# Fewer waits on TensorE, and one row transform a strip instead of two, in the second pass of an attention and Fourier layer kernel

## The chip, the cores and the metric

The kernel runs on the 8 cores of one Trainium2 chip as one program. Each core takes half of one of the 4 images and does not talk to the others. The time is device microseconds (us) of the slowest core, one launch.

## The reference

An image is 512 x 512 pixels of 64 channels. Layer 0 is attention in windows of 8 x 8 pixels (64 tokens, 4 heads of 16), layer 1 a Fourier layer that keeps 32 x 17 modes. Both are added to their input, after a group norm with groups of two channels.

```python
# layer 0
x = x + _L0_conv_ref(_gn(x), modulator, w_qkv, b_qkv, w_proj, b_proj)
#   windows of 8x8 -> tokens + modulator -> q, k, v -> softmax(q k^T / 4) v -> projection
# layer 1
x = x + _L1_conv_ref(_gn(x), W_real, W_imag)
#   rfftn -> keep modes [:, :, r0:r0+32, :17] -> einsum("bimn,mnio->bomn") -> irfftn
```

## The kernel before

There are four passes. Pass 1 sums x and its squares for the first norm. Pass 2, by far the longest, does the whole attention of an image, and of its result takes the sums of squares for the second norm and the Fourier transform along the rows (the width). Pass 3 does the transform along the columns and mixes the modes, pass 4 transforms back, adds and stores.

**Strips and ticks.** Pass 2 goes over S = 64 strips of 8 image rows. A strip has NC = 8 chunks, and each chunk is worked on in several ticks one after the other, so that the engines overlap: in tick (s, c) TensorE makes the scores of chunk c-2 (`scores`), the values of chunk c-4 (`values`), turns two banks of shifted scores of chunk c-3 by products with the identity (`turn`, u = 0 and 1), projects one row out (`project_out`), and projects v and then q and k of chunk c (`project_v`, `project_qk`). Everything is float32. The order on every engine is the order in which the functions of its `tick` are called; engines meet through semaphores alone. TensorE's instruction stream is written out in full, without loops.

**Who follows whom.** Scores go to VectorE, which in `less_maximum` takes the largest of each row (L801) and subtracts it (L805), first for half 0 (banks 0 and 1 of `score_banks`), then for half 1 (banks 2 and 3). `turn` u = 1 writes into bank 0 of `score_banks`, so it waits for `shift_ok` of the next chunk's half 0. The turned scores go to ScalarE's exponentials (`probs`), then to `values`. ScalarE also spreads v (L714), moves q and k out of the projection banks (L724), and does the logarithm and its exponential for the division (L745, L748). GpSimd masks k (L876, `kh_ok`), folds (L890) and adds up squares.

**The row transform.** The rows of a strip are folded by GpSimd (`fold`, sum and difference of the two row halves, four groups of two rows each, `fold_ok`) into `folded`. `width_transform` on TensorE multiplies them by `fwd_w`, in tick 2 for rows 0 to 3 and in tick 6 for rows 4 to 7: 8 products each, of 128 columns, into `modes_out`, a part of bank 3 of `score_banks` that the scores leave free. ScalarE moves each result to `width_modes` (`move_modes`, L735, `y_ok`), and SyncE stores them to HBM in the strip's last step.

**Waits.** `wait_item(engine, semaphore, s, offset, per, n)` waits for the count that chunk or strip n of strip s + offset stands for. Several waits ahead of one product: the product carries one, and instructions of their own (EVENT_SEMAPHORE, line L93) carry the others, up to two each.

**Loads.** SyncE issues, in every second tick, once `project_qk` of that tick is done, a load of `x_t` (256 KB, L477) and one of `x` (256 KB, L482); from strip 32 on also a store of the finished rows (256 KB). Instructions of the engines come from HBM too, by queues of their own ("instruction").

Of the kernel before, what the change touches and what calls it, by code (L numbers as in the profile page):

```python
# [381 lines left out]
def pass2(nc, ext, x1, y1, stats1, sqsum, ones, xs, shared, early_w, v_diag, ones_diag, b_q, k, consts, late_consts,  # L382
# [20 lines left out]
    with ExitStack() as c:  # L403
# [12 lines left out]
        folded = sb("folded", [P, 2, PS, 2, C])  # L416
# [12 lines left out]
        modes_out = score_banks[:, 3 * 512 + 2 * P:3 * 512 + 3 * P]  # L429
# [44 lines left out]
        def _(sp):  # L474
# [15 lines left out]
            def body(s):  # L490
# [37 lines left out]
                if live(s, -3):  # L528

                    wait_item(sp, y_ok, s, -3, 2, 2)  # L530
                    slot = (s - 3) % 2
                    for eo, (row, count) in enumerate(MODE_ROWS):
                        for r in range(2):
                            part = 32 * (2 * eo + r)
                            sp.dma_start(y1v[image(s - 3, S), r, row:row + count],
                                         width_modes[part:part + count, slot].rearrange("k h (i c) -> k (h i) c", c=C))\
                                .then_inc(y_stored[slot], 16)
# [8 lines left out]
        def _(pe):  # L546
            def scores(s, t):
# [3 lines left out]
                wait_item(pe, kh_ok, s, -1, NC, t + 1)  # L551
                wait_item(pe, shift_ok, s, -1, 2 * NC, 2 * t)
                wait_item(pe, probs_ok[1], s, -1, NC, t - 1)
                wait_item(pe, qk_ok, s, -1, NC, t + 1)
# [12 lines left out]
            def width_transform(s, half):  # L567
# [3 lines left out]
                wait_item(pe, fold_ok, s, -3, NG, 2 * half + 2)  # L571
                wait_item(pe, y_ok, s, -3, 2, half)
                if not live(s, -1, 4 * half):
                    pe.wait_ge(shift_ok, 2 * NC * S)
                for a in range(2):
                    for eo in range(2):
                        for r in range(2):
                            o = 32 * (2 * eo + r)
                            rows = slice(4 * half + 2 * r, 4 * half + 2 * r + 2)
                            last = nc.tensor.matmul(modes_out[o:o + 32, :], fwd_w[:, eo, a, :], folded[:, eo, rows, a, :],  # L580
# [3 lines left out]
            def values(s, t):  # L584
# [4 lines left out]
                for u in range(UN):  # L589
                    wait_item(pe, probs_ok[u], s, -1, NC, t + 1)  # L590
                wait_item(pe, vd_ok, s, -1, NC, t + 1)
# [17 lines left out]
            def turn(s, t, u):  # L609
# [3 lines left out]
                if u == 0:  # L613
                    wait_item(pe, probs_ok[0], s, -1, NC, t)
                    wait_item(pe, shift_ok, s, -1, 2 * NC, 2 * t + 1)
                else:
                    wait_item(pe, shift_ok, s, -1, 2 * NC, 2 * t + (3 if live(s, -1, t + 1) else 2))
                    wait_item(pe, probs_ok[1], s, -1, NC, t)
# [8 lines left out]
            def project_out(s, c):  # L627
# [7 lines left out]
                wait_item(pe, x1_ok, s, off, PS, r)  # L635
                wait_item(pe, heads_ok, s, off, NC, NC)
# [5 lines left out]
            def project_v(s, c):  # L642
# [3 lines left out]
                wait_item(pe, qk_ok, s, -1, NC, c)  # L646
                wait_item(pe, vd_ok, s, -1, NC, c)
# [21 lines left out]
            def tick(s, c):  # L669
                scores(s, c - 2)  # L670
                if c in (2, 6):
                    width_transform(s, c // 4)
# [18 lines left out]
            pe.wait_ge(y_ok, 2 * S)  # L691
# [7 lines left out]
        def _(act):  # L699
# [27 lines left out]
            def move_modes(s, half):  # L727
# [3 lines left out]
                wait_item(act, y_ps, s, -3, 2, half + 1)  # L731
                slot = (s - 3) % 2
                if half == 0 and s >= 5:
                    act.wait_ge(y_stored[slot], (s - 3) // 2 * 64)
                nc.scalar.activation(width_modes[:, slot, half], modes_out, ACT.Copy).then_inc(y_ok, 1)  # L735
# [33 lines left out]
            def tick(s, c):  # L769
                spread_v(s, c - 1)  # L770
                if c in (2, 6):
                    move_modes(s, c // 4)
# [18 lines left out]
        def _(dve):  # L791
            def less_maximum(s, c, half):
# [4 lines left out]
                if half == 1 and c in (2, 6) and live(s, -3):  # L797
                    wait_item(dve, y_ok, s, -3, 2, c // 4 + 1)
# [69 lines left out]
        def _(pool):  # L868
# [11 lines left out]
            def fold(s, c):  # L880
# [5 lines left out]
                wait_item(pool, y_ps, s, off - 1, 2, g // 2 + 1)  # L886
                rows = slice(2 * g, 2 * g + 2)
                side = lambda a: xs[:, (s + off) % RING, rows, :, a, :].rearrange("p r i c -> p (r i) c")
                for eo, op in enumerate((ALU.add, ALU.subtract)):
                    last = nc.gpsimd.tensor_tensor(folded[:, eo, rows].rearrange("p r i c -> p (r i) c"), side(0), side(1), op)  # L890
# [412 lines left out]
```

## Time and profile before

| what | value |
|---|---|
| median of 3 runs | 2805.47 us (2796.02 to 2957.79) |
| profiled execution | 2813.04 us, span of its slowest core 2811.3 us |
| spans of the 8 cores | 2772.7 to 2811.3 us |
| busy shares of the span | TensorE 92%, ScalarE 75%, VectorE 73%, GpSimd 56% |
| granted TensorE clock from 500 to 2500 us | 1.00 (2.4 GHz) |

A busy TensorE share counts a product from its start to a modelled end, so neighbouring products overlap and short waits between them do not show as idle time. PE is TensorE's products, PEld its weight loads, PEldq its sequencer, DVE is VectorE, ACT ScalarE, POOL GpSimd. "issue" as the releaser of a wait means that the profile knows of nothing the engine waited for. A float32 product has two PE records and two PEld records; one of `turn` has one of each.

### The profile page before, as it was taken

What the parts mean: (1) busy time and instruction counts of PE and PEld (TensorE: products, weight loads), DVE (VectorE), ACT (ScalarE), POOL (GpSimd) and SP (SyncE); (2) the same over time, 40 slices, a digit from 0 to 9 for tenths busy, and PEclk for the clock granted to TensorE, in tenths of its full rate; (3) what the DMA queues carried; (4) which work ended last, traced back from release to release, by engine and by line L of the source; (5) the groups of instructions that cost most, each with busy time, mean ns of one, the idle gap of its engine ahead of it and who ended that gap; (6) DMA issues with size and microseconds to landing.
All of it is one profiled execution on the core that took longest, in us unless ns stands there. A gap on an engine that the chain in (4) does not pass through costs nothing. (4 is left out here: it accounts for less than half of the span.)

```text
span 2811.3 us, 151198 instructions; the slowest of 8 cores (2772.7 to 2811.3 us)
## 1 busy us (share of the span) xinstructions
PE 2576.7 (92%) x63982; PEld 1818.8 (65%) x63982; DVE 2054.8 (73%) x3384; ACT 2103.8 (75%) x5095; POOL 1564.8 (56%) x2058
## 2 busy tenths in 40 slices
PE   7888989999999999999999999999989899897983
PEld 1115667777777777777776766767667677675851
DVE  8996778777777877778787777777777677771362
ACT  5666788888888888888888888888878788781210
POOL 0004667676676766767676666766666566662000
PEclk9998999999999999999999999999999999996765
DMA  9994332222222222222233333333333333215799
GB/s 319 335 329 111 92 90 68 64 67 65 66 66 66 66 66 66 67 65 72 60 93 91 93 94 88 96 91 93 91 83 96 84 95 93 77 45 190 255 336 336
DMA packets 135854, 331.37 MB, mean 118 GB/s; under 512 B 33620, under 2 KB 34516, under 8 KB 118808
## 3 DMA queue, kind: packets, MB, share of 16 engines
q1 hardware_dynamic: 135192, 321.69, 38.8%
q8 instruction: 519, 8.50, 1.3%
q14 instruction: 143, 1.17, 0.2%
HBM read 254.26 MB, written 67.37 MB: 114 GB/s over the span
## 5 line engine op out<-in xcount | busy, mean ns | idle before, releaser
L801 DVE TENSOR_REDUCE peak<-score_banks 128x8 f32<-128x512 f32 x1024 | 701.3, 685 | 192.0 <-PE score_banks L561 188.8
L876 POOL TENSOR_SCALAR k_heads<-qk_sb,b_q,head_mask 128x256 f32<-128x256 f32 x1024 | 557.4, 554 | 396.1 <-ACT qk_sb L724 396.1
L805 DVE TENSOR_TENSOR shifted<-score_banks,peak 128x512 f32<-128x512 f32 x1024 | 707.7, 691 | 35.1
L714 ACT ACTIVATE v_diag<-proj_banks 64x128 f32<-64x128 f32 x2048 | 555.2, 271 | 236.4 <-PE proj_banks L665 180.8
L890 POOL TENSOR_TENSOR folded<-xs 128x256 f32<-128x256 f32 x512 | 362.6, 729 | 309.1 <-DVE xs L835 309.1
L835 DVE TENSOR_TENSOR xs<-proj_banks,xs 128x256 f32<-128x256 f32 x512 | 217.0, 424 | 306.2 <-PE proj_banks L665 293.3
L911 POOL TENSOR_TENSOR shared<-shared,mod_cur 128x512 f32<-128x512 f32 x256 | 326.5, 1276 | 196.6 <-DVE w_qk L849 196.6
L596 PE MATMUL value_bank<-probs,v_diag 128*32 128x64 f32 x16384 | 357.7, 222 | 58.5 <-issue 56.8
L561 PE MATMUL score_banks<-k_heads,qk_sb 32*64 32x128 f32 x16384 | 376.8, 282 | 36.3 <-issue 34.3
L902 POOL TENSOR_TENSOR sum_sq<-sum_sq,sq 128x512 f32<-128x512 f32 x256 | 327.5, 1279 | 72.0 <-ACT sq L766 70.8
L596 PEld LDWEIGHTS value_bank<-probs,v_diag 128*32 128x32 f32 x16384 | 273.1, 109 | 140.5 <-issue 138.0
L724 ACT ACTIVATE qk_sb<-proj_banks,b_q 128x512 f32<-128x512 f32 x512 | 351.1, 686 | 9.6
L622 PEld LDWEIGHTS turn_bank<-ident,shifted 128*128 128x128 f32 x2048 | 215.2, 140 | 217.2 <-issue 217.0
L605 PE MATMUL value_bank<-probs,ones_diag 128*32 128x256 f32 x4096 | 335.3, 380 | 8.0 <-issue 7.5
L622 PE MATMUL turn_bank<-ident,shifted 128*128 128x128 f32 x2048 | 337.9, 287 | 4.5 <-issue 4.2
L756 ACT ACTIVATE probs<-score_banks 128x512 f32<-128x512 f32 x512 | 300.0, 586 | 41.7 <-PE score_banks L622 39.3
L561 PEld LDWEIGHTS score_banks<-k_heads,qk_sb 32*64 32x64 f32 x16384 | 241.3, 131 | 137.1 <-issue 133.6
L622 PE MATMUL score_banks<-ident,shifted 128*128 128x128 f32 x2048 | 324.9, 281 | 1.2 <-issue 0.6
L639 PE MATMUL proj_banks<-w_out,heads 128*128 128x128 f32 x2048 | 318.7, 279 | 4.2 <-DVE xs L835 4.2
L665 PE MATMUL proj_banks<-shared,w_qk 64*64 64x128 f32 x8192 | 320.8, 271 | 1.2 <-issue 1.1
L756 ACT ACTIVATE probs<-turn_bank 128x512 f32<-128x512 f32 x512 | 302.1, 590 | 0.0
L639 PEld LDWEIGHTS proj_banks<-w_out,heads 128*128 128x128 f32 x2048 | 272.7, 194 | 9.1 <-DVE xs L835 6.0
(130 smaller groups left out, 2920.0 us busy)
## 6 DMA issues: line engine op xcount, KB each, us to landing
p_x<-in_x SPq DMA_DIRECT2D x64, 1024.0 KB, 7.5
shared<-in_x_t SPq DMA_DIRECT2D x256, 256.0 KB, 3.4
xs<-in_x SPq DMA_DIRECT2D x256, 256.0 KB, 3.8
x<-xs SPq DMA_DIRECT2D x112, 256.0 KB, 4.1
room<-in_w_mix SPq DMA_DIRECT2D x6, 2176.0 KB, 16.9
shared<-x SPq DMA_DIRECT2D x8, 1024.0 KB, 20.2
early_w<-x SPq DMA_DIRECT2D x8, 1024.0 KB, 16.8
room<-x SPq DMA_DIRECT2D x8, 1024.0 KB, 16.0
```

Source lines behind the costliest of these rows:

```text
L561: last = nc.tensor.matmul(score_banks[to:to + 64, o:o + P], qk_sb[rows, t % 4, ab, 0, twin, :], k_heads[rows, t % 4, ab, twin].rearrange(" ...
L596: nc.tensor.matmul(value_bank[o:o + 32, pair * N:pair * N + N], v_diag[:, t % NC, ab, pair % 2, pair // 2, g].rearrange("p h k -> p (h k)" ...
L605: last = nc.tensor.matmul(value_bank[o:o + 32, CH * N:2 * CH * N], ones_diag[:].rearrange("p h k -> p (h k)"), every, start=True, stop=True)
L622: last = nc.tensor.transpose((turn_bank, score_banks)[u][:, o:o + P], shifted[:, t % 2, u, g, twin].rearrange("p h n -> p (h n)"), ident[:])
L639: last = nc.tensor.matmul(heads_out[:, i], tok, w_out[:], start=True, stop=True)
L714: last = nc.scalar.activation(dst[:, :, :, h, :], src, ACT.Copy)
L724: nc.scalar.activation(qk_sb[:, t % 4].rearrange("p o i w n -> p o (i w n)"), qk_out, ACT.Identity, bias=b_q[:, 0:1]).then_inc(qk_ok, 1)
L756: nc.scalar.activation(probs[:, t % 2, u].rearrange("p w g a n -> p (w g a n)"), score_banks[:, 0:512] if u else turn_bank[:], ACT.Exp).th ...
L801: nc.vector.tensor_reduce(peak[:, t % 2, half], rows, axis=AX.X, op=ALU.max).then_inc(peak_ok, 1)
L805: nc.vector.tensor_tensor(shifted[:, t % 2, half].rearrange("p g w h n -> p g (w h) n"), rows, peak[:, t % 2, half].unsqueeze(3).to_broadc ...
L876: last = nc.gpsimd.tensor_scalar(k_heads[:, c % 4, :, :, h, :], qk_sb[:, c % 4, :, 1], b_q[:, 1:2], head_mask[:, h:h + 1], ALU.add, ALU.mult)
L890: last = nc.gpsimd.tensor_tensor(folded[:, eo, rows].rearrange("p r i c -> p (r i) c"), side(0), side(1), op)
```

## The change

On TensorE, waits are left out where an earlier wait of the same stream covers them: `scores` no longer waits for `qk_ok`, `values` keeps `heads_ok` and `probs_ok[0]`, `turn` u = 0 waits for nothing and u = 1 for `shift_ok` alone, `project_out` drops `x1_ok` and `heads_ok`, `project_v` keeps `xt_sum` (all but in the first and last ticks). The row transform is done once a strip, in tick 6, as 8 products of 256 columns; `folded` has its axes in another order so that each product's operand is one pattern, `modes_out` is twice as wide, and `move_modes`, the wait of `less_maximum` and those on `y_ps` and `y_ok` follow.

```diff
@@ setup
-        folded = sb("folded", [P, 2, PS, 2, C])
+        folded = sb("folded", [P, 2, 2, PS, C])
-        modes_out = score_banks[:, 3 * 512 + 2 * P:3 * 512 + 3 * P]
+        modes_out = score_banks[:, 3 * 512 + 2 * P:3 * 512 + 4 * P]
@@ SyncE
-                    wait_item(sp, y_ok, s, -3, 2, 2)
+                    wait_item(sp, y_ok, s, -3, 1, 1)
@@ TensorE, scores
-                wait_item(pe, kh_ok, s, -1, NC, t + 1)
                 wait_item(pe, shift_ok, s, -1, 2 * NC, 2 * t)
                 wait_item(pe, probs_ok[1], s, -1, NC, t - 1)
-                wait_item(pe, qk_ok, s, -1, NC, t + 1)
+                wait_item(pe, kh_ok, s, -1, NC, t + 1)
@@ width_transform
-                wait_item(pe, fold_ok, s, -3, NG, 2 * half + 2)
-                wait_item(pe, y_ok, s, -3, 2, half)
-                if not live(s, -1, 4 * half):
+                wait_item(pe, y_ok, s, -3, 1, 0)
+                wait_item(pe, fold_ok, s, -3, NG, NG)
+                if not live(s, -1, 4):
                     pe.wait_ge(shift_ok, 2 * NC * S)
...
-                            rows = slice(4 * half + 2 * r, 4 * half + 2 * r + 2)
-                            last = nc.tensor.matmul(modes_out[o:o + 32, :], fwd_w[:, eo, a, :], folded[:, eo, rows, a, :],
+                            rows = folded[:, eo, a].rearrange("p (h r e) c -> p h r (e c)", h=2, r=2)[:, :, r]
+                            last = nc.tensor.matmul(modes_out[o:o + 32, :], fwd_w[:, eo, a, :], rows,
@@ values
-                for u in range(UN):
-                    wait_item(pe, probs_ok[u], s, -1, NC, t + 1)
-                wait_item(pe, vd_ok, s, -1, NC, t + 1)
+                wait_item(pe, probs_ok[0], s, -1, NC, t + 1)
+                if not live(s, -1, t + 2):
+                    wait_item(pe, probs_ok[1], s, -1, NC, t + 1)
+                if not live(s, -1, t + 3):
+                    wait_item(pe, vd_ok, s, -1, NC, t + 1)
@@ turn
-                if u == 0:
-                    wait_item(pe, probs_ok[0], s, -1, NC, t)
+                later = live(s, -1, t + 1)
+                if u == 1:
+                    wait_item(pe, shift_ok, s, -1, 2 * NC, 2 * t + (3 if later else 2))
+                elif not later:
                     wait_item(pe, shift_ok, s, -1, 2 * NC, 2 * t + 1)
-                else:
-                    wait_item(pe, shift_ok, s, -1, 2 * NC, 2 * t + (3 if live(s, -1, t + 1) else 2))
-                    wait_item(pe, probs_ok[1], s, -1, NC, t)
@@ project_out
-                wait_item(pe, x1_ok, s, off, PS, r)
-                wait_item(pe, heads_ok, s, off, NC, NC)
+                if not live(s, -1, c - 2):
+                    wait_item(pe, x1_ok, s, off, PS, r)
+                if not live(s, -1, c - 4):
+                    wait_item(pe, heads_ok, s, off, NC, NC)
@@ project_v
-                wait_item(pe, qk_ok, s, -1, NC, c)
-                wait_item(pe, vd_ok, s, -1, NC, c)
+                if not live(s, ended(c)[0]):
+                    wait_item(pe, qk_ok, s, -1, NC, c)
+                    wait_item(pe, vd_ok, s, -1, NC, c)
@@ TensorE, tick
-                if c in (2, 6):
-                    width_transform(s, c // 4)
+                if c == 6:
+                    width_transform(s)
@@ ScalarE, move_modes
-                nc.scalar.activation(width_modes[:, slot, half], modes_out, ACT.Copy).then_inc(y_ok, 1)
+                nc.scalar.activation(width_modes[:, slot].rearrange("p h n -> p (h n)"), modes_out, ACT.Copy).then_inc(y_ok, 1)
@@ VectorE, less_maximum
-                if half == 1 and c in (2, 6) and live(s, -3):
-                    wait_item(dve, y_ok, s, -3, 2, c // 4 + 1)
+                if half == 1 and c == 6 and live(s, -3):
+                    wait_item(dve, y_ok, s, -3, 1, 1)
@@ GpSimd, fold
-                wait_item(pool, y_ps, s, off - 1, 2, g // 2 + 1)
+                wait_item(pool, y_ps, s, off - 1, 1, 1)
```

On TensorE, in the middle of pass 2, a tick with the row transform reads before as follows (L561 is `scores`, L580 the transform, L596 and L605 `values`, L622 `turn`, L639 `project_out`; `score_banks`, `value_bank`, `turn_bank` and `proj_banks` are PSUM; the names in brackets are the semaphores of the waits).

```order
L561 MATMUL score_banks<-k_heads,qk_sb 64x128 [waits probs_ok1,qk_ok,shift_ok,kh_ok]
L561 MATMUL score_banks<-k_heads,qk_sb 64x128 x15
L580 MATMUL score_banks<-folded,fwd_w 32x128 [waits y_ok,fold_ok]
L580 MATMUL score_banks<-folded,fwd_w 32x128 x7
L596 MATMUL value_bank<-probs,v_diag 32x64 [waits probs_ok1,vd_ok,probs_ok0,heads_ok]
L596 MATMUL value_bank<-probs,v_diag 32x64 x15
L605 MATMUL value_bank<-probs,ones_diag 32x256 x4
L622 MATMUL turn_bank<-ident,shifted 128x128 [waits shift_ok,probs_ok0]
L622 MATMUL turn_bank<-ident,shifted 128x128 x3
L622 MATMUL score_banks<-ident,shifted 128x128 [waits probs_ok1,shift_ok]
L622 MATMUL score_banks<-ident,shifted 128x128 x3
L639 MATMUL proj_banks<-w_out,heads 128x128 [waits x1_ok,heads_ok,vd_ok,qk_ok]
```

The same stretch of TensorE in tick 6 of the changed kernel; its lines are numbered anew.

```order
L560 MATMUL score_banks<-k_heads,qk_sb 64x128 [waits kh_ok,probs_ok1,shift_ok]
L560 MATMUL score_banks<-k_heads,qk_sb 64x128 x15
L579 MATMUL score_banks<-folded,fwd_w 32x256 [waits fold_ok,y_ok]
L579 MATMUL score_banks<-folded,fwd_w 32x256 x7
L597 MATMUL value_bank<-probs,v_diag 32x64 [waits probs_ok0,heads_ok]
L597 MATMUL value_bank<-probs,v_diag 32x64 x15
L606 MATMUL value_bank<-probs,ones_diag 32x256 x4
L622 MATMUL turn_bank<-ident,shifted 128x128 x4
L622 MATMUL score_banks<-ident,shifted 128x128 [waits shift_ok]
L622 MATMUL score_banks<-ident,shifted 128x128 x3
L641 MATMUL proj_banks<-w_out,heads 128x128 [waits vd_ok,qk_ok]
```

No product changed its place; the brackets are shorter, the transform's products are twice as wide, and the one of tick 2 is gone.

On ScalarE, the move of the transform's result stands before between the spreading of v (L714) and the move of q and k (L724), with 128 columns, in ticks 2 and 6.

```order
L714 ACTIVATE v_diag<-proj_banks 64x2x4x16 [waits value_ps,x1_ok,qk_ps]
L714 ACTIVATE v_diag<-proj_banks 64x2x4x16 x3
L735 ACTIVATE width_modes<-score_banks 128x128 [waits y_ps]
L724 ACTIVATE qk_sb<-proj_banks,b_q 128x512 [waits score_ps,kh_ok,qk_ps]
L745 ACTIVATE log_sum<-value_bank 128x256 [waits heads_ok,inv_ok,value_ps]
```

In the changed kernel, tick 6:

```order
L717 ACTIVATE v_diag<-proj_banks 64x2x4x16 [waits value_ps,x1_ok,qk_ps]
L717 ACTIVATE v_diag<-proj_banks 64x2x4x16 x3
L738 ACTIVATE width_modes<-score_banks 128x256 [waits y_ps,y_stored0]
L727 ACTIVATE qk_sb<-proj_banks,b_q 128x512 [waits score_ps,kh_ok,qk_ps]
L748 ACTIVATE log_sum<-value_bank 128x256 [waits heads_ok,inv_ok,value_ps]
```

The move keeps its place between the same two neighbours, is twice as wide, and stands there once a strip.

## Rows read from the trace of the kernel before

**Rows 1.** The profile's page: busy time and instructions, and the queue of TensorE's instructions

```profile
PE 2576.7 (92%) x63982; PEld 1818.8 (65%) x63982; DVE 2054.8 (73%) x3384; ACT 2103.8 (75%) x5095; POOL 1564.8 (56%) x2058
...
q8 instruction: 519, 8.50, 1.3%
```

**Rows 2.** TensorE in two stretches of pass 2: us, busy (records), clock, DMA share, GB/s

```profile
500.00:1500.00 1000.00, 968.62 (x27304) 1.00 0.26 68
1500.00:2400.00 900.00, 844.81 (x23459) 1.00 0.35 91
```

**Rows 3.** Timeline of TensorE, two ticks without a hole: start us, us, operation, records

```profile
1094.44 0.69 PE L561 MATMUL score_banks<-k_heads,qk_sb 32*64 32x128 f32 x32
1095.06 0.65 PE L596 MATMUL value_bank<-probs,v_diag 128*32 128x64 f32 x32
1095.53 0.61 PE L605 MATMUL value_bank<-probs,ones_diag 128*32 128x256 f32 x8
1096.08 0.66 PE L622 MATMUL turn_bank<-ident,shifted 128*128 128x128 f32 x4
1096.71 0.66 PE L622 MATMUL score_banks<-ident,shifted 128*128 128x128 f32 x4
1097.20 0.61 PE L639 MATMUL proj_banks<-w_out,heads 128*128 128x128 f32 x4
...
1098.58 0.69 PE L561 MATMUL score_banks<-k_heads,qk_sb 32*64 32x128 f32 x32
1099.20 0.65 PE L580 MATMUL score_banks<-folded,fwd_w 128*32 128x128 f32 x16
1099.66 0.63 PE L596 MATMUL value_bank<-probs,v_diag 128*32 128x64 f32 x32
...
1100.65 0.66 PE L622 MATMUL turn_bank<-ident,shifted 128*128 128x128 f32 x4
1101.14 0.60 PE L622 MATMUL score_banks<-ident,shifted 128*128 128x128 f32 x4
...
1102.95 0.36 PE L561 MATMUL score_banks<-k_heads,qk_sb 32*64 32x128 f32 x8
```

**Rows 4.** Timeline of TensorE, a tick with a hole in `values`

```profile
1207.55 0.42 PE L596 MATMUL value_bank<-probs,v_diag 128*32 128x64 f32 x14
1208.45 0.44 PE L596 MATMUL value_bank<-probs,v_diag 128*32 128x64 f32 x17 [0.48 <-issue]
```

**Rows 5.** Windows cut at the holes at 1208.3, 1218.0 and 1227.4 us: PE, PEld, DVE, ACT, POOL

```profile
1208.30:1218.00 9.70, 8.65 (x247) 6.58 (x247) 7.46 (x14) 8.33 (x22) 6.76 (x9) 1.00 0.21 58
1218.00:1227.40 9.40, 8.82 (x247) 6.82 (x246) 6.66 (x13) 7.62 (x20) 5.82 (x9) 1.00 0.21 59
```

**Rows 6.** Line L93, the waits that are instructions of TensorE's sequencer: ns min/median/max

```profile
L93 PEldq EVENT_SEMAPHORE  x4713: 51/51/2530, 222.0 to 2548.5; - x197
```

**Rows 7.** DMA from 1208 to 1218.4 us: rate in 40 slices of 0.26 us; instruction packets

```profile
GB/s 0 0 0 0 0 0 0 0 0 63 0 0 0 0 0 0 0 0 126 165 205 102 197 268 284 236 221 189 95 24 0 0 0 0 0 0 0 0 0 0
...
q8 instruction: 2, 0.03, 1.4%
```

**Rows 8.** Who waited for whom, 500 to 2400 us: us in total, times, longest us

```profile
PEld score_banks L622 <- DVE shifted L805: 45.3, 217, 0.3
PE value_bank L596 <- issue: 45.9, 65, 2.2
...
PE score_banks L561 <- issue: 26.6, 32, 2.1
```

**Rows 9.** Timeline of ScalarE and VectorE in the transform's tick of Rows 3

```profile
1099.22 1.12 ACT L714 ACTIVATE v_diag<-proj_banks 64x128 f32<-64x128 f32 x4
...
1100.37 0.28 ACT L735 ACTIVATE width_modes<-score_banks 128x128 f32<-128x128 f32 x1
...
1100.71 0.68 DVE L801 TENSOR_REDUCE peak<-score_banks 128x8 f32<-128x512 f32 x1
1101.11 0.39 ACT L745 ACTIVATE log_sum<-value_bank 128x256 f32<-128x256 f32 x1
```

More of the change, by code:

```diff
@@ L565, in scores, with width_transform @@
                 last.then_inc(score_ps, 1)
-            def width_transform(s, half):
+            def width_transform(s):
                 if not live(s, -3):
                     return
-                wait_item(pe, fold_ok, s, -3, NG, 2 * half + 2)
-                wait_item(pe, y_ok, s, -3, 2, half)
-                if not live(s, -1, 4 * half):
+                wait_item(pe, y_ok, s, -3, 1, 0)
+                wait_item(pe, fold_ok, s, -3, NG, NG)
+                if not live(s, -1, 4):
                     pe.wait_ge(shift_ok, 2 * NC * S)
@@ L690, in _ @@
             pe.wait_ge(sum_ok, NG * S)
-            pe.wait_ge(y_ok, 2 * S)
+            pe.wait_ge(y_ok, S)
             for k in range(GRP):
@@ L725, in move_qk, with move_modes @@
                                      bias=b_q[:, 0:1]).then_inc(qk_ok, 1)
-            def move_modes(s, half):
+            def move_modes(s):
                 if not live(s, -3):
                     return
-                wait_item(act, y_ps, s, -3, 2, half + 1)
                 slot = (s - 3) % 2
-                if half == 0 and s >= 5:
+                if s >= 5:
                     act.wait_ge(y_stored[slot], (s - 3) // 2 * 64)
-                nc.scalar.activation(width_modes[:, slot, half], modes_out, ACT.Copy).then_inc(y_ok, 1)
+                wait_item(act, y_ps, s, -3, 1, 1)
+                nc.scalar.activation(width_modes[:, slot].rearrange("p h n -> p (h n)"), modes_out, ACT.Copy).then_inc(y_ok, 1)
             def inverse_sums(s, t):
@@ L770, in tick @@
                 spread_v(s, c - 1)
-                if c in (2, 6):
-                    move_modes(s, c // 4)
+                if c == 6:
+                    move_modes(s)
                 move_qk(s, c - 1)
@@ L885, in fold @@
                 wait_item(pool, x1_ok, s, off, PS, 2 * g + 2)
-                wait_item(pool, y_ps, s, off - 1, 2, g // 2 + 1)
+                wait_item(pool, y_ps, s, off - 1, 1, 1)
                 rows = slice(2 * g, 2 * g + 2)
-                side = lambda a: xs[:, (s + off) % RING, rows, :, a, :].rearrange("p r i c -> p (r i) c")
+                side = lambda a: xs[:, (s + off) % RING, rows, :, a, :]
                 for eo, op in enumerate((ALU.add, ALU.subtract)):
-                    last = nc.gpsimd.tensor_tensor(folded[:, eo, rows].rearrange("p r i c -> p (r i) c"), side(0), side(1), op)
+                    last = nc.gpsimd.tensor_tensor(folded[:, eo, :, rows].rearrange("p i r c -> p r i c"), side(0), side(1), op)
                 last.then_inc(fold_ok, 1)
```

## The prediction, made before the changed kernel ran

> **What bounds the kernel now.** I read the page first: TensorE is busy 92% of the span, the other engines 56% to 75% [rows 1], and its waits of pass 2 run from 222.0 to 2548.5 us [rows 6], so pass 2 is 2326 of 2811 us and TensorE is the engine to follow.
>
> Next I want the time of a strip. By the code a tick has 54 float32 products (16 scores, 20 values, 2 out, 8 v, 8 q and k) with two PE records each and 8 of `turn` with one, 116 records; a strip has 8 ticks and 16 transform products, 928 + 32 = 960 records. From 500 to 1500 us that makes 27304 / 960 = 28.4 strips of 35.16 us, and from 1500 to 2400 us, where rows are also stored, 23459 / 960 = 24.4 strips of 36.83 us [rows 2].
>
> Then I look in the timeline for what a strip would take if nothing went wrong. In the stretch of [rows 3] a tick lasts 4.14 us (scores at 1094.44, the next at 1098.58) and one with a transform 4.37 us (to 1102.95). A strip is then 6 x 4.14 + 2 x 4.37 = 33.58 us. So 1.58 us a strip are lost in the first half and 3.25 us in the second: 32 x 1.58 + 32 x 3.25 = 155 us in all.
>
> Two things are to be seen in these rows. First, the tick without a transform is not TensorE's own time: take the transform's 0.46 us (1099.20 to 1099.66) out of 4.37 and 3.91 is left, 0.23 less than 4.14. It sits at `turn` u = 1, which starts 0.63 us after u = 0 without a transform and 0.49 us with one [rows 3]; its weight load waits for VectorE's subtraction, 217 times [rows 8]. Second, the lost time is in holes like the one of [rows 4]: 14 records of `values`, 0.48 us of nothing, 17 more. No semaphore stands inside a group, and the releaser is "issue". The windows cut at such holes tell what it is: 247 products and 247 weight loads [rows 5], and with 4713 wait instructions in 512 ticks [rows 6], 9.2 a tick, some 18 of those: 512 instructions. The page has 519 packets of instructions with 8.50 MB, 16.4 KB each, and (2 x 63982 + 4713) / 519 = 256 [rows 1, 6]. TensorE's instructions come in blocks of 256, and a hole opens where a block is late. [Rows 7] shows why: the first block of that stretch comes alone, in the 10th slice; the second comes in the 29th, at the end of the burst of loads, 5 us after the first, while TensorE works through a block in 33.58 / 7.79 = 4.31 us (7.79 blocks a strip, below). The loads come every second tick, about every second block.
>
> **The row transform.** Two groups of 8 products of 128 columns cost 2 x 0.46 = 0.92 us. One group of 8 with 256 columns streams as many columns and saves one change of group. No row has that shape; the bounds are 0.92 us (nothing saved) and about 0.86, twice the 0.43 that 0.46 would be without a change. I take 0.89. But tick 2 loses its cover: without the transform it waits for VectorE as the other ticks do, 4.14 instead of 4.37, and tick 6 becomes 3.91 + 0.89 = 4.80. A strip without holes goes from 33.58 to 7 x 4.14 + 4.80 = 33.78 us, 0.20 us more; over 64 strips **+13 us**.
>
> ScalarE moves 256 columns at once: 0.39 us as its logarithm of the same shape, against 2 x 0.28 [rows 9], 0.17 us a strip less, beside TensorE. Does it wait? The transform ends 0.62 + 0.89 + 0.18 (the last product's tail, 0.64 - 0.46) = 1.69 us after the scores' start; ScalarE reaches that move 1.79 us after it (1100.37 - 1098.58) [rows 3, 9]: it does not, by 0.1 us. Its move ends near 2.2 us, and VectorE, which reached half 1 at 2.13 us (1100.71), waits 0.1 us once a strip, with a quarter of its time idle: nothing. If that cover is gone, see the slower case. GpSimd's folds keep their elements in other steps; it is 56% busy, and I count nothing.
>
> **The waits.** By the order, the brackets of a tick hold 19 names before and 9 after (3, 2, 0, 1, 2, 1). One rides on the product and two share an instruction, so 9 wait instructions become 3. None of those taken away held TensorE up: the only semaphore in [rows 8] is VectorE's, and it stays. What of the instructions themselves? At 51 ns [rows 6], 6 x 512 of them are 157 us if they lie on the path, and nothing if the sequencer does them ahead. The scores' group is 0.62 us long both ahead of `values`, with two wait instructions (1094.44 to 1095.06), and ahead of the transform, with one (1098.58 to 1099.20) [rows 3]. That says nothing, and I take **0**; 157 us stay as the far bound.
>
> **The blocks.** A strip is 2 x 960 + 9.2 x 8 = 1994 instructions before, 7.79 blocks. It loses 48 waits, 8 products of 4 instructions and one wait of the transform: 1913, or 7.47 blocks, 4.1% fewer. TensorE now works 33.78 / 7.47 = 4.52 us on a block instead of 4.31, so each late block is late by 0.21 us less. In 1900 us there are 97 holes in `values` and `scores` alone, of 0.75 us idle on average [rows 8]; idle time leaves out the tail of the products ahead, about 0.25 us, so these cost about 97 of the 28.4 x 1.58 + 24.4 x 3.25 = 124 us lost there. The other 27 us are shorter ones, say 50 to 60. So 97 + 55 = 152 holes lose 0.21 us each, 32 us, over the whole pass (x 1.2) 38 us; 4% fewer blocks are another 5 us, and a sequencer with fewer waits to do gets a little further ahead of the array, another 5 us by guess. **-48 us**, between 0 and -155.
>
> The sum is 13 - 48 = -35 us on the profiled execution's 2813 us (its span is 2811.3). That execution is 0.3% above the median of the three runs, and I take the same step from the median: 2805.5 - 35 = **2771 us**, 1.2% faster. A measurement of this kernel can tell about 2% from no change.
>
> **Rivals.**
> A: the time goes with the blocks. If the chain of fetches (ask, load, use, ask again) set the pace everywhere, pass 2 would shrink by 4.1%: 2326 x 0.041 = 94 us, 2711 us. For it: the two stretches of [rows 5] are 4.85 and 4.7 us a block, longer than the array needs. Against it: in [rows 3] the array runs whole ticks at 4.31 us a block with no hole.
> B: the blocks give nothing. A load burst may delay its block by whatever it did, and the holes move elsewhere in the tick; then only the lost cover counts, 2805.5 + 13 = 2818 us. For it: the loads are as many as before and meet a block as often. Against it: 0.21 us more slack a block is arithmetic. The Trainium skill (Runtime: NRT & Kernel Launch, Instruction fetch mechanics) says that crossing a block's boundary is mostly hidden. By that rule there would be no holes to shorten and the result would be this one; the holes of [rows 4, 5], 512 instructions apart, speak against it here.
> C: the wait instructions are on the path after all, 157 us less and 13 more: 2661 us. Against it: the equal 0.62 us above.
> D, slower: the wide transform holds up ScalarE. It has 0.1 us of cover; if a hole or the wider group puts its end later than ScalarE's arrival, ScalarE stands ahead of the move of q and k, VectorE stands ahead of half 1, and the next scores wait for both. It decides from 0.9 us a strip (64 x 0.9 = 58 us, and 13): 2876 us. Against it: ScalarE idles a quarter of the time, and tick 6 is 0.43 us longer.
>
> **How the numbers follow.** The forecast (2750 to 2795) has 0.55, A 0.22, B 0.15, C 0.03, D 0.05. The range goes from A to B, 2711 to 2818, and leaves out C and D, 0.08. Faster by over 2% (under 2749) are A, C and the lowest 0.03 of the forecast: 0.28. Slower by over 2% is D: 0.05. Within 2%: 0.67.
>
> **What would show it.** In the changed kernel's profile: some 500 instruction packets instead of 519; ticks of 4.14 us without a hole, and 4.80 us with the transform; `turn` u = 1 waiting for VectorE in 7 ticks of 8; wait instructions near 3 a tick; holes still 512 or 256 instructions apart, shorter and fewer; ScalarE's move of the modes without a wait ahead of it. Strips of 34.8 us in the first half and 36.1 in the second would bear out the sum. I am wrong if ticks without a hole get shorter than 4.14 us (then the waits did cost), if the holes keep their length, or if ScalarE waits for `y_ps` by more than 0.5 us.

## The result, and the profile after

The changed kernel takes 2723.3 us (median of 6 runs, beside 2802.5 us of the kernel before on the same chip): a ratio of 0.971 with a 95% interval of 0.968 to 0.973, 2.9% faster. In some executions one die is granted a lower clock and the kernel takes some per cent longer; the ratios, and the times of the experiments below, leave those out. The forecast was 2771 us, 1.2% faster, with a range of 2711 to 2818 us; the time lies inside the range, the gain is more than twice the forecast. The profiled execution took 2724.1 us with a span of 2722.3, 89 us less than before. The page, as in [rows 1]:

```profile
PE 2559.4 (94%) x62958; PEld 1783.1 (65%) x62958; DVE 2057.5 (76%) x3384; ACT 2089.9 (77%) x5031; POOL 1563.2 (57%) x2058
...
q8 instruction: 499, 8.18, 1.3%
```

The two stretches of pass 2, as in [rows 2], and the wait instructions with their first and last time, as in [rows 6]:

```profile
500.00:1500.00 1000.00, 994.62 (x27745) 1.00 0.23 72
1500.00:2400.00 900.00, 879.58 (x24320) 1.00 0.33 92
```

```profile
L93 PEldq EVENT_SEMAPHORE  x1607: 51/51/2532, 222.8 to 2454.7; - x179
```

Pass 2 ends 94 us earlier (2454.7 against 2548.5), so all of the gain is there. A strip now has 944 records: 27745 / 944 = 29.4 strips of 34.02 us, then 24320 / 944 = 25.8 of 34.93 us. What would a strip take with no hole? The timeline of TensorE, a tick with and one without the transform, answers to [rows 3]:

```profile
1096.84 0.69 PE L560 MATMUL score_banks<-k_heads,qk_sb 32*64 32x128 f32 x32
1097.46 0.65 PE L597 MATMUL value_bank<-probs,v_diag 128*32 128x64 f32 x32
...
1098.48 0.66 PE L622 MATMUL turn_bank<-ident,shifted 128*128 128x128 f32 x4
1099.11 0.66 PE L622 MATMUL score_banks<-ident,shifted 128*128 128x128 f32 x4
...
1100.97 0.69 PE L560 MATMUL score_banks<-k_heads,qk_sb 32*64 32x128 f32 x32
1101.60 1.07 PE L579 MATMUL score_banks<-folded,fwd_w 128*32 128x256 f32 x16
1102.48 0.63 PE L597 MATMUL value_bank<-probs,v_diag 128*32 128x64 f32 x32
...
1105.78 0.69 PE L560 MATMUL score_banks<-k_heads,qk_sb 32*64 32x128 f32 x32
```

The first tick lasts 4.13 us, the transform's group 0.88 us (1101.60 to 1102.48), and the next scores start 4.81 us after 1100.97. So a strip without holes is 33.7 to 33.8 us, as forecast, and the holes now take 32 x (34.02 - 33.78) + 32 x (34.93 - 33.78) = 45 us in the pass where they took 155. The waits of the same 1900 us, as in [rows 8], with ScalarE's for the modes:

```profile
PEld score_banks L622 <- DVE shifted L808: 70.2, 330, 0.2
PE value_bank L597 <- issue: 14.7, 26, 1.5
PE score_banks L560 <- issue: 4.3, 9, 1.5
...
ACT width_modes L738 <- PE score_banks L579: 0.4, 1, 0.4
```

Holes are 35 where 97 were, and of 0.54 us instead of 0.75. One that is left, as in [rows 4]:

```profile
1412.40 0.64 PE L597 MATMUL value_bank<-probs,v_diag 128*32 128x64 f32 x29
1413.78 0.25 PE L597 MATMUL value_bank<-probs,v_diag 128*32 128x64 f32 x2 [0.73 <-issue]
```

### The profile page after: what moved, and what is told of

Same layout as the page of the kernel before. It is cut to its first block and busy times, and to the rows that moved or that the text cites. A ratio compares the mean times of both kernels' runs of the same rounds, so it can differ in the third digit from the quotient of the medians.

```text
span 2722.3 us, 145916 instructions; the slowest of 8 cores (2696.8 to 2722.3 us)
## 1 busy us (share of the span) xinstructions
PE 2559.4 (94%) x62958; PEld 1783.1 (65%) x62958; DVE 2057.5 (76%) x3384; ACT 2089.9 (77%) x5031; POOL 1563.2 (57%) x2058
## 5 line engine op out<-in xcount | busy, mean ns | idle before, releaser
L560 PE MATMUL score_banks<-k_heads,qk_sb 32*64 32x128 f32 x16384 | 362.0, 282 | 7.8 <-issue 6.6
L597 PE MATMUL value_bank<-probs,v_diag 128*32 128x64 f32 x16384 | 345.5, 222 | 17.3 <-issue 15.4
L622 PEld LDWEIGHTS turn_bank<-ident,shifted 128*128 128x128 f32 x2048 | 215.2, 140 | 212.4 <-issue 212.4
L622 PE MATMUL turn_bank<-ident,shifted 128*128 128x128 f32 x2048 | 337.3, 287 | 0.8 <-issue 0.8
L597 PEld LDWEIGHTS value_bank<-probs,v_diag 128*32 128x32 f32 x16384 | 264.2, 110 | 109.2 <-issue 95.9
L606 PE MATMUL value_bank<-probs,ones_diag 128*32 128x256 f32 x4096 | 326.3, 380 | 6.3 <-issue 6.2
L622 PE MATMUL score_banks<-ident,shifted 128*128 128x128 f32 x2048 | 330.1, 284 | 0.5 <-DVE shifted L808 0.5
L560 PEld LDWEIGHTS score_banks<-k_heads,qk_sb 32*64 32x64 f32 x16384 | 234.9, 131 | 98.8 <-issue 95.4
```

Of the source, the lines that this page charges most:

```text
L560: last = nc.tensor.matmul(score_banks[to:to + 64, o:o + P], qk_sb[rows, t % 4, ab, 0, twin, :], k_heads[rows, t % 4, ab, twin].rearrange(" ...
L597: nc.tensor.matmul(value_bank[o:o + 32, pair * N:pair * N + N], v_diag[:, t % NC, ab, pair % 2, pair // 2, g].rearrange("p h k -> p (h k)" ...
L622: last = nc.tensor.transpose((turn_bank, score_banks)[u][:, o:o + P], shifted[:, t % 2, u, g, twin].rearrange("p h n -> p (h n)"), ident[:])
```

## The experiments

For each kernel "holes" is worked out as above: the strip time in the two windows of its own profile, less its strip without holes (33.58 us with two transforms, 33.78 with one), over 64 strips. Ratios are to the kernel before, run on the same chip; the forecast texts call the two readings "block theory" (blocks of instructions come late) and "wait theory" (the wait instructions themselves hold TensorE up).

### The two parts alone

**waits_only**, the kernel before with the changed kernel's waits:

```diff
-                wait_item(pe, kh_ok, s, -1, NC, t + 1)
                 wait_item(pe, shift_ok, s, -1, 2 * NC, 2 * t)
                 wait_item(pe, probs_ok[1], s, -1, NC, t - 1)
-                wait_item(pe, qk_ok, s, -1, NC, t + 1)
+                wait_item(pe, kh_ok, s, -1, NC, t + 1)
...
```

> The kernel before with TensorE's waits of the changed kernel, and the two row transforms a strip as they were. A strip holds 47.6 fewer wait instructions of TensorE, 1946 instructions instead of 1994. Block theory (holes come from blocks of 256 instructions that arrive late behind the loads, and shrink with the time that a block lasts): a block lasts 33.58/7.60 = 4.42 us instead of 4.31, halfway to the changed kernel's 4.52, and nothing is lost to the waits for VectorE: 45 to 65 us less than before, a ratio of 0.977 to 0.984. Wait theory (the repeated wait instructions themselves hold TensorE's sequencer up and so make the holes): nearly the whole gain in holes comes back here, 95 to 110 us less, a ratio of 0.961 to 0.966.

**merge_only**, the changed kernel with TensorE's waits of the kernel before:

```diff
+                wait_item(pe, kh_ok, s, -1, NC, t + 1)
                 wait_item(pe, shift_ok, s, -1, 2 * NC, 2 * t)
                 wait_item(pe, probs_ok[1], s, -1, NC, t - 1)
-                wait_item(pe, kh_ok, s, -1, NC, t + 1)
+                wait_item(pe, qk_ok, s, -1, NC, t + 1)
...
```

> The changed kernel with TensorE's waits as they were before, so only the row transform is merged. A strip holds 1961 instructions, 33 fewer than before, of which one is a wait. Block theory: a block lasts 33.78/7.66 = 4.41 us, the same as without the repeated waits, so the holes shrink by the same 45 to 65 us; the lost cover of the transform takes 13 of it: 32 to 52 us less than before, a ratio of 0.981 to 0.989. Wait theory: all the repeated waits are still there, so the holes stay, and only the 13 us of lost cover are seen: a ratio of 1.000 to 1.006.

Measured: waits_only 2772.2 us, 0.988 [0.984, 0.992], 35 us less. merge_only 2852.4 us, 1.017 [1.010, 1.024], 45 us *more*. Together they give 79 us less. Neither theory had this: of waits_only the block theory comes nearest (45 to 65 us less), and of merge_only both were off. The stretches of waits_only (960 records a strip), then of merge_only (944):

```profile
500.00:1500.00 1000.00, 979.76 (x27733) 1.00 0.26 70
1500.00:2400.00 900.00, 856.87 (x23943) 0.99 0.34 93
```

```profile
500.00:1500.00 1000.00, 953.37 (x26221) 1.00 0.27 65
1500.00:2400.00 900.00, 845.00 (x23018) 0.99 0.34 91
```

That is 113 us of holes with the new waits alone and 171 with the merged transform alone, against 155. In both, ticks without a hole last 4.13 to 4.14 us as before, so the difference is in the holes only.

### The loads

**before_split** and **after_split**: SyncE starts the load of `xs` a tick after that of the transposed input, so each tick has half a burst.

```diff
                     if live(s, 1):
+                        if s:
+                            wait_item(sp, qk_ps, s, -1, NC, 2 * g + 1)
                         if s >= RING - 1:
```

> The kernel before with one wait more on SyncE's queue: the load of the normalised input for the next strip starts one tick after the load of the input itself, not together with it, so a burst of loads comes every tick and is half as long instead of every second tick. TensorE's instructions are the same. Block theory: a fetch waits behind a load for about half as long, and the holes of 155 us in all fall to a third or less: 80 to 120 us less than before, a ratio of 0.957 to 0.971. Wait theory, or a block that is late for a reason other than the loads: no change, 0.998 to 1.002. If the loads then come late for the work that reads them, slower.

> The changed kernel with the same wait more on SyncE's queue, so that the loads come every tick and half as long. Block theory: of the 45 us that are left in holes at least half goes: 20 to 45 us less than the changed kernel, a ratio to before of 0.955 to 0.964. Any theory without the loads: as the changed kernel, 0.971.

Measured: before_split 2779.6 us, 0.991 [0.987, 0.994], 28 us less, holes 119 us. after_split 2714.5 us, 0.967 [0.962, 0.972], holes 33 us, not told apart from the changed kernel by its interval. The direction is the block theory's, the size a third of what I expected: the holes are three quarters of what they were.

**before_tiny**, **merge_tiny**, **after_tiny**: from strip 8 on the loads bring a sixteenth, so the results are wrong from there. The load of `xs` is cut in the same way.

```diff
-                part = slice(WG * N * g, WG * N * (g + 1))
+                part = slice(WG * N * g, WG * N * (g + 1) if strip < 8 else WG * N * g + WG * N // 16)
...
```

> The kernel before, but from strip 8 on each load of the input and of the transposed input brings a sixteenth of its columns (the rest is what an earlier strip left, so the output is wrong from there). Stores, waits and all instructions stay. Load theory (a block comes late because its fetch stands behind a load; spreading the loads left their sum in the way and so gave only 28 us): nearly all of the holes go, 110 to 150 us less than before, a ratio of 0.945 to 0.960. Stream theory (fetching, filling and crossing a block takes about as long as the array needs for its 256 instructions, loads or not): at most 50 us less, 0.982 or more.

> The merged transform with the old waits, and loads of a sixteenth from strip 8 on (the output is wrong from there). Load theory: what made this kernel 47 us slower than the one before is how its blocks meet the loads; without them only the lost cover of the transform is left over the kernel before with the same small loads, 10 to 20 us more than that one. Stream theory: the 30 us or more between them stay.

> The changed kernel with loads of a sixteenth from strip 8 on (the output is wrong from there). Load theory: the 40 to 45 us of holes that are left go, a ratio to before of 0.952 to 0.960, and this kernel is as fast as the one before with small loads or 13 us slower. Stream theory: this kernel keeps its lead of 60 us or more over that one.

Measured: before_tiny 0.964 [0.959, 0.969] at 2722.5 us, merge_tiny 0.968 [0.961, 0.976] at 2729.3, after_tiny 0.954 [0.949, 0.959] at 2693.2. TensorE in before_tiny, then in after_tiny:

```profile
500.00:1500.00 1000.00, 995.95 (x28372) 1.00 0.06 14
1500.00:2400.00 900.00, 887.41 (x25089) 1.00 0.13 39
```

```profile
500.00:1500.00 1000.00, 1000.00 (x27962) 1.00 0.06 14
1500.00:2400.00 900.00, 898.54 (x25056) 1.00 0.14 41
```

Holes: 36 us instead of 155, and 3 instead of 45. So the loads make three quarters of the holes, and merge_only's loss of 45 us is gone with them but for 7 us. But 29 us still lie between before_tiny and after_tiny, where the load theory had nothing or 13 us the other way and the stream theory 60 or more: both theories have a part of it.

### More instructions, no more waits

**after_more8**: two of the four sums over the probabilities are split in two.

```diff
-                        last = nc.tensor.matmul(value_bank[o:o + 32, CH * N:2 * CH * N],
-                                                ones_diag[:].rearrange("p h k -> p (h k)"), every, start=True, stop=True)
+                        parts = 2 if ab * 2 + g < 2 else 1
+                        for part in range(parts):
+                            some = bass.AP(first.tensor, first.offset + 2 * P * part, [list(first.ap[0]), [2 * P, 2 // parts], [other, 2], [1, N]])
+                            lo = (CH + part * CH // 2) * N
+                            last = nc.tensor.matmul(value_bank[o:o + 32, lo:lo + CH * N // parts],
+                                                    ones_diag[:].rearrange("p h k -> p (h k)"), some, start=True, stop=True)
```

> The changed kernel with two of the four sums over the probabilities of a tick written as two products of 128 columns instead of one of 256: eight instructions of TensorE more a tick, the same columns, no wait more. A strip holds 1978 instructions, between the merged kernel with the old waits (1961) and the kernel before (1994). Block theory: a block lasts 33.78/7.73 = 4.37 us and the holes come back, 80 to 120 us more than the changed kernel, a ratio to before of 1.00 to 1.014. Wait theory (only wait instructions make the holes): as the changed kernel, 0.970 to 0.976.

Measured: 2806.1 us, 0.994 [0.990, 0.998], 2.3% more than the changed kernel by the ratios, a little less than the forecast of 1.00 to 1.014. Its stretches (976 records a strip):

```profile
500.00:1500.00 1000.00, 971.73 (x27782) 1.00 0.29 68
1500.00:2400.00 900.00, 854.31 (x24164) 1.00 0.40 93
```

Ticks without a hole are still 4.13 to 4.14 us (1706.27 is followed by 1710.41 for the start of `values`), and the holes are 126 us instead of 45. So holes come back without one wait more: the added instructions need not be waits.

```profile
1706.27 0.65 PE L597 MATMUL value_bank<-probs,v_diag 128*32 128x64 f32 x32
1706.74 0.65 PE L610 MATMUL value_bank<-probs,ones_diag 128*32 128x128 f32 x12
...
1710.41 0.65 PE L597 MATMUL value_bank<-probs,v_diag 128*32 128x64 f32 x32
```

### The place of the border

That the holes lie at the borders of blocks can be counted. With TensorE's instructions numbered through, the products that start over 0.45 us after the one before them, between 500 and 2400 us, have the same number modulo 256, to within 3: 117 of 117 in the kernel before, 40 of 40 in the changed one, 71 of 75 in waits_only, 114 of 119 in merge_only, 84 of 84 in after_more8.

So the place in its tick of every border between two blocks is known, and with it what each border cost: the time from 4 records ahead of it to 12 behind it, over the median of the same stretch in the other ticks of its kind. Places count TensorE's instructions from the first product of the scores:

| kernel, ticks | 0-31 | 32-63 | 64-95 | 96-127 | 128-159 | 160-191 | from 192 |
|---|---|---|---|---|---|---|---|
| before, odd ticks | 0.42 | 0.94 | 0.69 | 0.87 | 0.37 | 0.02 | 0.04 us |
| before, even ticks | 0.03 | 0.16 | 0.26 | 0.56 | 0.28 | 0.29 | 0.03 us |
| after, odd ticks | 0.00 | 0.29 | 0.13 | 0.32 | 0.39 | 0.01 | 0.01 us |
| after, even ticks | 0.03 | 0.01 | 0.01 | 0.26 | 0.12 | 0.00 | 0.00 us |

The loads are issued at the end of an odd tick, and land 3.4 and 3.8 us later (medians), so they run in the even tick behind it. The border ahead of one in an odd tick mostly lies in that even tick, so the block between them is fetched beside the loads. The transform's ticks are even too.

A border in the projections (from about 190 on) is nearly free even in the kernel before. Since a strip has 1994 instructions there, 54 short of eight blocks, borders wander through the tick, and strips swing between 33.5 and 38 us every four to five strips (mean of the cores). So a strip was padded to exactly 2048 instructions, and the start of the padding chosen:

```diff
-                        last = nc.tensor.matmul(value_bank[o:o + 32, CH * N:2 * CH * N],
...
+                        parts = 2 if s > 1 else 1
...
                     wait_item(pe, shift_ok, s, -1, 2 * NC, 2 * t + (3 if later else 2))
+                    if s > 6 and t != 3:
+                        wait_item(pe, probs_ok[1], s, -1, NC, t)
```

That is **pad_good**; **pad_bad** has `s > 0` and `s > 1` in these places, **pad_good_split** also SyncE's wait from above.

> The changed kernel, padded so that a strip holds exactly 2048 instructions of TensorE, eight blocks of 256 (the four sums over the probabilities of a tick as eight products of 128 columns, and one repeated wait in seven ticks of eight). A block's border then falls in every tick at the same place, here 194 to 222 instructions after the first product of the scores, inside the projections. Place theory (a late block shows only where its border falls into the dense products behind the scores, since there the array has used up what the sequencer has issued ahead; in the kernel before, borders at 192 to 223 cost 0.04 to 0.07 us each): no holes though a block lasts only 33.78/8 = 4.22 us, 2690 to 2715 us, a ratio of 0.958 to 0.967. Count theory (only the time that a block lasts counts, 4.22 us against 4.31 before): more holes than before, 2830 us or more, a ratio of 1.00 to 1.03.

> As the padded kernel with borders at 194 to 222, the same 2048 instructions a strip, but the padding begins earlier by a few strips, so that a border falls in every tick 95 to 123 instructions after the first product of the scores, inside the products with the values. Place theory: what such borders cost in the kernel before, about 0.9 us in a tick with loads and 0.6 in one without, 8 times a strip: 250 to 400 us over the other padded kernel, a ratio of 1.05 to 1.12 to before. Count theory: the same time as the other padded kernel.

> The padded kernel with borders at 194 to 222 and the loads one tick apart, half a burst in every tick. Place theory: no holes to take away, as the padded kernel without this, within 5 us. If some holes are left there, because two loads in a burst delay a fetch by more than the array's lead, they go here: 5 to 20 us less.

Measured: pad_good 2695.0 us, 0.960 [0.956, 0.964]; pad_bad 2871.4 us, 1.025 [1.017, 1.034]; pad_good_split 2697.5 us, 0.961 [0.957, 0.966]. The same instructions a strip, 176 us apart. The direction is the place theory's and the count theory is out; but pad_bad is short of the 250 to 400 us and the 1.05 to 1.12 that were expected. TensorE's stretches in pad_good (1008 records a strip, so 33.80 and 33.85 us), then in pad_bad (37.02 and 36.70):

```profile
500.00:1500.00 1000.00, 1000.00 (x29824) 1.00 0.25 72
1500.00:2400.00 900.00, 899.46 (x26802) 1.00 0.31 94
```

```profile
500.00:1500.00 1000.00, 926.82 (x27231) 1.00 0.23 63
1500.00:2400.00 900.00, 839.12 (x24719) 1.00 0.31 91
```

pad_good has no hole of 0.25 us at any of 449 borders. In pad_bad TensorE waits for "issue" in one place only, 196 times:

```profile
PE value_bank L597 <- issue: 133.7, 196, 2.3
```

Over the whole a border there costs (37.02 - 33.80) / 8 = 0.40 us and (36.70 - 33.85) / 8 = 0.36 us, where 0.6 and 0.9 had been expected. Two things make it less. TensorE's wait for VectorE at `turn` u = 1 takes a part of a hole back: it is there 393 times in pad_good (first line) and 95 times in pad_bad (second).

```profile
PEld score_banks L628 <- DVE shifted L814: 67.4, 393, 0.2
PEld score_banks L628 <- DVE shifted L814: 16.2, 95, 0.2
```

And the borders are not alike: measured as in the table, but against pad_good, they cost 0.64 us in odd ticks, 0.35 us in even ticks without the transform and 0.04 us in the transform's ticks.

When the blocks are fetched differs with the place. First pad_bad: TensorE at the border (14 records of `values`, a hole), and the DMA rate from 1539 to 1551 us in 40 slices of 0.3 us.

```profile
1545.31 0.42 PE L597 MATMUL value_bank<-probs,v_diag 128*32 128x64 f32 x14
1546.32 0.44 PE L597 MATMUL value_bank<-probs,v_diag 128*32 128x64 f32 x17 [0.58 <-issue]
```

```profile
GB/s 0 0 0 0 0 0 102 191 184 259 376 382 219 89 0 0 0 0 27 0 89 116 184 206 137 188 139 42 6 55 0 0 0 0 0 0 0 0 55 287
```

The lone 55 in the 30th slice is the packet of instructions, at 1547.9 us, 1.6 us after the array passed the border. Then pad_good, whose border lies in the v projection at 1504.0 us, with the rate from 1499 to 1511 us:

```profile
1503.77 0.46 PE L662 MATMUL proj_banks<-w_v,shared 64*64 64x64 f32 x16
1504.06 0.62 PE L674 MATMUL proj_banks<-shared,w_qk 64*64 64x128 f32 x16
```

```profile
GB/s 198 89 27 7 55 0 0 0 109 225 314 184 55 14 0 0 0 55 0 0 0 0 68 205 184 259 341 355 239 62 27 61 0 0 0 0 7 82 246 205
```

Here the 55 is in the 18th slice, at 1504.2 us, 0.2 us after the border. Over all borders the packet starts 0.30 us after the array passes (10% to 90%: 0.07 to 0.81) in pad_good and 1.90 us after (1.21 to 2.75) in pad_bad. What a hole waits for can be read from the ends of these packets. At the borders where TensorE stands for over 0.25 us, it goes on 1.4 us (median) after the last packet of its instructions ended, in each of the kernels that have such borders: 1.28 to 1.55 us (5% to 95%) at 211 borders of pad_bad, 1.22 to 1.57 at 147 of the kernel before, and 1.32 to 1.78 at 53 of the changed one. In pad_good TensorE never gets so near: it passes a border 2.7 us (median) after the last packet ended, 1.5 at the least. So a hole is a block whose packet ended less than about 1.4 us before it was needed. In the stretch of pad_bad above that packet started at 1543.05 and took 1.81 us, beside the loads, and TensorE went on at 1546.32. Added up for pad_bad, 1.90 us to the start of the packet, 1.0 for it and 1.4 behind it are 4.3 us, as long as a block of 33.8 / 8 = 4.2 us; in pad_good 0.30 + 1.05 + 1.4 = 2.8 us leave 1.4 us to spare.

Why the packet starts so much later behind one place than behind the other is my reading only: the sequencer passes a border in the projections ahead of the array, and asks early. The waits ahead of the scores end 0.27 us (median of 449) before the array's first score product, so a border behind them is passed with next to no lead. No row shows when the sequencer asks.

A rival to it is that a bad place counts because of how its packets meet the loads. The table's count in before_tiny, whose borders wander through the same places, bears on it: in odd ticks borders at 32 to 127 cost 0.03, 0.03 and 0.19 us there, against 0.94, 0.69 and 0.87 with full loads. So most of the cost of a bad place needs the loads as well, and pad_good shows that with a good place the loads cost nothing. pad_bad with small loads was not run; it would tell what the place costs by itself.

### The padding with each form of the kernel

**before_good** is the kernel before with 12 sums of a strip split (`2 * ab + g < 1 + t % 2`) and a wait more in six ticks; **two_good** is waits_only with three of four sums split and six waits; **merge_good** is merge_only with 20 sums split and seven waits. All have 2048 instructions a strip. The wait more in before_good:

```diff
+                if s > 3 and c not in (2, 6):
+                    wait_item(pe, probs_ok[0], s, -1, NC, c - 3)
```

> The kernel before, with two transforms a strip and all of its waits, padded to 2048 instructions of TensorE a strip (54 more) so that a block's border falls in every tick 195 to 217 instructions after the first product of the scores. Place theory: no holes, and nothing of the change is needed for it: 2675 to 2700 us, a ratio of 0.953 to 0.963. Rival (the repeated waits keep the sequencer from getting ahead, wherever the borders fall): holes of 30 us or more are left, 0.970 or more.

> The kernel before with TensorE's waits of the changed kernel and two transforms a strip, padded to 2048 instructions with borders at 206 to 230. Place theory: no holes and the shorter floor of 33.58 us a strip instead of 33.78, so 13 us less than the padded changed kernel: 2675 to 2690 us, 0.953 to 0.960. Rival: the transform ticks, which issue 280 instructions in 4.38 us, leave the fetches too little time: 0.962 or more.

> The merged transform with the old waits (the kernel that was 1.7% slower than the one before), padded to 2048 instructions with borders at 196 to 222. Place theory: its loss came from where the borders fell, and goes: as the padded changed kernel, 0.957 to 0.967. Rival (the merged transform with the old waits is slow by itself): 0.975 or more.

Measured: before_good 2692.7 us, 0.955 [0.953, 0.957]; two_good 2689.0 us, 0.955 [0.951, 0.958]; merge_good 2704.8 us, 0.959 [0.957, 0.962]. TensorE in before_good (984 records a strip: 33.62 and 33.78 us):

```profile
500.00:1500.00 1000.00, 999.65 (x29266) 1.00 0.25 73
1500.00:2400.00 900.00, 897.13 (x26218) 1.00 0.31 95
```

With the borders placed, the old waits cost nothing that can be measured (before_good and two_good), merge_only's loss is gone, and the merged transform is the slower form: merge_good takes 12 us more than before_good and 16 us more than two_good. The kernel before, with 54 instructions *more* a strip, beats the changed kernel.

## Why the prediction was right and where it failed

- **The strip without holes: right.** 4.14 and 4.80 us were forecast, 4.13 and 4.81 read. `turn` u = 1 waits for VectorE in 330 ticks of 441 instead of 217, three quarters where 7 of 8 was forecast; where there are no holes (pad_good) it is 393 of 449. The shortest 16 strips in a row take 540.8 us with one transform (pad_good) and 537.6 with two (before_good): 0.20 us a strip, 13 us over the pass, as forecast.
- **The transform: right.** 0.88 to 0.89 us for eight products of 256 columns, forecast 0.89. ScalarE waited for the modes once in 1900 us, so D did not happen.
- **The wait instructions cost nothing on the path: right.** Ticks of 4.13 to 4.14 us with 9 of them and with 3; C is out. They count as instructions of the blocks: without them the holes of waits_only are 42 us less.
- **The holes: that they are late blocks was right, the term for how much they shrink was not.** This is the step that failed: "each late block is late by 0.21 us less", -48 us. Measured, 155 us became 45, -110 us. 13 - 110 = -97 us is what pass 2 shows (-94), and 499 packets confirm the count of blocks. The arithmetic had the wrong form: it shortened a fixed number of holes. Counted as in the table, 155 of 411 borders before cost over 0.2 us, 0.85 us on average; of 412 after, 58 did, 0.72 us on average. The profile's idle times say the same with a larger change of size: 97 holes of 0.75 us became 35 of 0.54. So holes got somewhat shorter, but above all fewer: a block whose packet ends over about 1.4 us before it is needed costs nothing, and a little more time takes many blocks across that line. after_more8 shows the same: its blocks last 4.37 us instead of 4.52, which by the arithmetic would return 152 x 1.2 x 0.15 = 27 us; some 124 borders cost over 0.2 us and 81 us came back. The arithmetic also left out where in the tick a border falls, which pad_good and pad_bad show to be worth 176 us. Between before and after that is not the difference: in both the borders wander over all places, and in most columns of the table they cost less than half of what they did. But time a block is not the whole cause either: merge_only's blocks last 4.41 us and its holes grew.
- **Rival A** (2711 us) came nearest the time, but its reason, that the chain of fetches paces the whole pass, does not hold: before_good has 2.7% more blocks than the kernel before and ran 4.5% faster, and after_tiny has no holes with as many blocks as the changed kernel. **Rival B** is out for this kernel. The rule of the Trainium skill behind it (Runtime: NRT & Kernel Launch, Instruction fetch mechanics), that crossing a block's boundary is mostly hidden, agrees with pad_good (no hole at 449 borders) and not with pad_bad (0.36 to 0.40 us at each of 413, on average).
- **Open:** why the merged transform with the old waits alone lost 45 us. It has 33 instructions a strip fewer than the kernel before, so the count of instructions has the wrong sign for it. Its trace has 140 borders of 400 that cost over 0.2 us, of 0.99 us each, against 155 of 0.85: not more holes but longer ones. Small loads or placed borders take the loss away (merge_tiny, merge_good), so it is made by how borders and loads meet; which meeting costs was not found.

## What to carry to other kernels

Where an engine is busy over 90% and its idle time is "issue" inside a group of products that no wait stands in, count instructions from hole to hole before touching anything: 256 or a multiple points to late blocks of instructions. Then the number of instructions a period matters as a number modulo 256: make the period a whole number of blocks and try the places of the border, here best in the projections, ahead of the waits of the scores, even if that takes more instructions. An edit that takes out instructions moves every border, so its time alone says little about what the edit is worth; compare it with the borders held in place.

## What the runs showed of the hardware

- With 2048 instructions of TensorE a strip the kernel took 2695.0 us or 2871.4 us by where the borders of the blocks fell, 6.5% apart.
- TensorE goes on 1.4 us (median) after the packet of its next block has ended, where it stood for over 0.25 us at a border: 1.2 to 1.6 us at 147 borders of the kernel before and 211 of pad_bad.
- A packet of instructions starts 0.1 to 0.8 us after the array has passed a border in pad_good and 1.2 to 2.8 us after it in pad_bad (10% to 90%). The packet itself takes 0.9 us at the least, 1.0 us at the median and 2.4 us at the most in pad_good.
- A float32 product of 256 columns split into two of 128 costs the array about 0.01 us: the tick with the transform goes from 4.80 to 4.85 us with four of them split, and the other ticks stay at 4.14, as they wait for VectorE.
- One load of 256 KB in each tick instead of two in every second one took 36 of the 155 us of holes away (28 us of the time); loads a sixteenth as large took 119.
